# V taken from the input as loaded, rstd multiplied into Wv, and normalised values kept in a ring for the extrema alone

**Profiler page.** The page is one execution under the profiler, slowest core; times in us unless marked ns, Lnnn a source line. Parts: engine busy times, 40 slices in busy tenths (PEclk is TensorE's granted clock), DMA queues, the critical chain, the costliest instruction groups (busy, mean ns, idle before and its releaser), DMA issues.

```text
span 494.9 us, 6812 instructions
## 1 busy us (share of the span) xinstructions
PE 428.0 (86%) x2198; PEld 363.3 (73%) x2198; DVE 377.7 (76%) x623; ACT 218.6 (44%) x318; POOL 109.8 (22%) x145
## 2 busy tenths in 40 slices
PE   0066999998999999996049999999999999999994
PEld 0022444565687777774049999999999999999994
DVE  5689997656368999999896894894895886786761
ACT  1358538774688888885033312411411511521200
POOL 1164000000549898986500000000000000000000
PEclk9997899998999999999569999999999999999999
DMA  8953000114218888889000002003003003003003
GB/s 337 413 214 72 0 0 2 32 32 127 73 32 165 164 166 167 152 152 198 0 0 2 0 24 104 1 1 127 0 0 127 0 0 128 0 0 127 0 0 127
DMA packets 14437, 40.41 MB, mean 82 GB/s; under 512 B 1363, under 2 KB 8150, under 8 KB 14294
## 3 DMA queue, kind: packets, MB, share of 16 engines
q0 software_dynamic: 8400, 15.34, 16.3%
q1 hardware_dynamic: 6022, 24.89, 12.9%
HBM read 30.79 MB, written 9.44 MB: 81 GB/s over the span
## 4 chain that ended last, share of the span: by engine, by line
PE 65%; DVE 9%; ACT 8%; DMA 6%; issue 5%; POOL 3%; SPq 1%; DVEq 0%; ACTq 0%; POOLq 0%
PE psum L805 47%; PE psum L695 11%; DMA xn<-x 3%; DMA table_ring<-inverse 2%; DVE scratch L950 2%; ACT scratch L550 2%; PE psum L677 2%; PE psum L688 2%; PE psum L749 1%; ACT scratch L544 1%; DVE value L976 1%; ACT psum L541 1%; DMA value<-x 1%; PE psum L738 1%; DVE class_max L959 1%
## 5 line engine op out<-in xcount | busy, mean ns | idle before, releaser
L805 PE MATMUL psum<-v_ring,u_w 128*128 128x384 f32 x1296 | 234.5, 343 | 9.0 <-DVE v_ring L1062 9.0
L805 PEld LDWEIGHTS psum<-v_ring,u_w 128*128 128x128 f32 x1296 | 234.2, 189 | 9.0 <-issue 9.0
L628 ACT ACTIVATE v_ring<-v_buf 128x768 fp32r<-128x768 f32 x36 | 30.5, 846 | 106.0 <-PE psum L805 100.1
L749 PE MATMUL psum<-wq_sb,scratch 128*128 128x256 f32 x288 | 72.7, 383 | 1.3 <-ACT scratch L550 1.3
L749 PEld LDWEIGHTS psum<-wq_sb,scratch 128*128 128x128 f32 x288 | 49.5, 190 | 13.5 <-ACT scratch L550 1.3
L695 PE MATMUL psum<-xn,scratch 128*128 128x512 f32 (+1 forms) x120 | 57.1, 623 | 2.3 <-ACT value L512 2.3
L1062 DVE TENSOR_TENSOR v_ring<-v_buf,v_ring 128x768 fp32r<-128x768 f32 x36 | 34.3, 952 | 22.2 <-ACT v_ring L628 22.2
L695 PEld LDWEIGHTS psum<-xn,scratch 128*128 128x128 f32 x120 | 23.0, 200 | 27.3 <-issue 27.0
L876 DVE TENSOR_REDUCE ext<-xn (+1 forms) x24 | 40.1, 1744 | 0.9 <-POOL xn L380 0.6
L383 POOL DMA_DIRECT2D table_ring<-inverse x24 | 20.3, 846 | 85.9 <-PE psum L738 85.6
L635 ACT ACTIVATE odd_b<-psum 128x384 f32<-128x384 f32 x24 | 11.8, 491 | 61.2 <-PE psum L805 61.2
(11 more groups left out here) (104 smaller groups left out, 546.1 us busy)
## 6 DMA issues: line engine op xcount, KB each, us to landing
xn<-x SPq DMA_DIRECT2D x12, 768.0 KB, 12.0
out<-value SPq DMA_DIRECT2D x6, 1536.0 KB, 5.2
value<-x POOLq DMA_DIRECT2D x21, 384.0 KB, 5.4
table_ring<-inverse POOLq DMA_DIRECT2D x24, 288.0 KB, 5.4
region_w<-wconv SPq DMA_DIRECT2D x6, 384.0 KB, 3.2
region_w<-forward SPq DMA_DIRECT2D x1, 1728.0 KB, 19.7
scratch<-x SPq DMA_DIRECT2D x3, 384.0 KB, 4.5
scratch<-wvT SPq DMA_DIRECT2D x1, 256.0 KB, 11.4
```

The lines of the kernel that those rows point to most:

```text
L628: act.activation(split_part(p, 0), transformed(p), ACT.Copy).then_inc(s_hi, 1)
L749: pe.matmul(query_ps[:, d], fq[:, j, a, d * P:(d + 1) * P], wq_sb[:, a, :], start=a == 0, stop=False)
L805: last = pe.matmul(product(p, m).rearrange("p t w -> p (t w)"), u_w[:, n, p, wl, m * P:(m + 1) * P], v_ring[:, p % VS, vl, :, n // 3, n % ...
```

**Old kernel.**

| what | before |
|---|---|
| time, median of 3 runs | 498.42 us (494.4 to 498.48) |
| profiled execution, its time | 496.68 us |
| profiled execution, its span | 494.9 us |
| TensorE busy | 428.0 us (86%) |
| VectorE busy | 377.7 us (76%) |
| ScalarE busy | 218.6 us (44%) |
| GpSimd busy | 109.8 us (22%) |
| chain that ended last, by engine | PE 65%, DVE 9%, ACT 8%, DMA 6%, issue 5%, POOL 3% |
| `v_half` matmuls, 120 records | 57.1 us, 623 ns each |
| extrema, 24 reductions | 40.1 us, 1744 ns each |

**Computes.**

```python
def _gn(v, G=32, eps=1e-5):             # v: 1 x 256 x 96 x 96
    m, s = mean and variance over each group of 8 channels and all pixels
    return (v - m) / sqrt(s + eps)

def _freq_filter(x):                    # per channel
    a = abs(x)
    mn = a.min(pixels); ptp = a.max(pixels) - mn
    q = floor(255.0 * (a - mn) / ptp)
    f = fftshift(fft2(q))
    ... # low frequencies of f, then abs(ifft2(.))

fuse = _gn(x)
fuse_Value = Wv @ fuse + bv             # 256 x 9216, the "V" below
x = x + fuse_Value + fuse_Value * mask  # mask from the filtered, convolved queries
x = x + conv3x3(_gn(x), weight_matrix)
```

**Patch.** V is now computed from `xn` as it was loaded. For that VectorE multiplies rstd of the input channels into the two halves of Wv, and the mean's share is subtracted through the bias: TensorE multiplies the scaled Wv with the mean, and ScalarE writes `bv_centred`. The normalised values go into a ring of three loads in `scratch`, which only the extrema read; the levels take rstd and the mean into their scale and bias. Fourteen chunks of V now run ahead of the loop, through three pairs of banks; ScalarE normalises half 1 between the copies of V. The loop carries six halves of V, one in every third chunk. The loops over chunks and loads on the touched engines are unrolled.

```diff
-VLEAD = 11
-VPAIRS = CHUNKS - 1 - VLEAD
+VLEAD = 14
+VSTEP = CHUNKS // (2 * (CHUNKS - 1 - VLEAD))
+VBANKS = 3
+NSLOTS = 3
+NORM_AFTER = (8, 10, 12, 15, 17, 19)
...
+        normed = scratch[:, 0:NSLOTS * LOADW].rearrange("p (s n) -> p s n", s=NSLOTS)
...
+        bv_centred = fb("bv_centred", [P, HALVES])
...
-        v_first_ps = [psum[:, 2 * c:2 * c + 2] for c in range(LOADW // CHUNK)]
+        v_lead_ps = [psum[:, 2 * c:2 * c + 2] for c in range(VBANKS)]
+        v_mean_ps = psum[:, 7, 64:64 + HALVES]
...
             for c in range(LOADS):
-                v = xn[:, 0, c * LOADW:(c + 1) * LOADW]
-                pool.tensor_scalar(v, v, rstd[:, 0, 0:1], nbias[:, 0, 0:1], ALU.mult, ALU.add).then_inc(s_xn[0], 1)
+                if c >= NSLOTS:
+                    pool.wait_ge(s_ext, 2 * (c - NSLOTS + 1))
+                pool.tensor_scalar(normed[:, c % NSLOTS], xn[:, 0, c * LOADW:(c + 1) * LOADW], rstd[:, 0, 0:1], nbias[:, 0, 0:1], ALU.mult, ALU.add).then_inc(s_xn[0], 1)
...
             def normalise(i):
-                v = xn[:, 1, i * LOADW:(i + 1) * LOADW]
-                act.activation(v, v, ACT.Identity, bias=nbias[:, 0, 1:2], scale=rstd[:, 0, 1:2]).then_inc(s_xn[1], 1)
+                act.wait_ge(s_ext, 2 * (LOADS + i - NSLOTS + 1))
+                act.activation(normed[:, (LOADS + i) % NSLOTS], xn[:, 1, i * LOADW:(i + 1) * LOADW], ACT.Identity, bias=nbias[:, 0, 1:2], scale=rstd[:, 0, 1:2]).then_inc(s_xn[1], 1)
...
-            for i in range(LOADS):
-                normalise(i)
-                if 1 <= i <= LOADW // CHUNK:
-                    for m in range(HALVES):
-                        v_copy(i - 1, m, v_first_ps[i - 1])
-            with act.Fori(LOADW // CHUNK, VLEAD) as c:
-                v_copy(c, 0)
-                v_copy(c, 1)
-            act.wait_ge(s_xn[0], LOADS)
+            act.wait_ge(s_vmean, 1)
+            for m in range(HALVES):
+                act.activation(bv_centred[:, m:m + 1], v_mean_ps[:, m:m + 1], ACT.Identity, scale=-1.0,
+                               bias=bv_sb[:, m:m + 1]).then_inc(s_vbias, 1)
+            act.wait_ge(s_vbias, HALVES)
+            for h in range(2 * VLEAD):
+                v_copy(h // 2, h % 2, v_lead_ps[h // 2 % VBANKS])
+                if h in NORM_AFTER:
+                    normalise(NORM_AFTER.index(h))
             act.wait_ge(s_qz, 2)
-            alternating(act, lambda c, slot, j: levels(c, slot, j, copy=False), 0, 1)
-            alternating(act, levels, 1, VPAIRS + 1)
-            alternating(act, lambda c, slot, j: levels(c, slot, j, copy=False), VPAIRS + 1, PAIRS)
+            for c in range(CHUNKS):
+                levels(c)
+                if c % VSTEP == 0:
+                    v_copy(VLEAD + c // VSTEP // 2, c // VSTEP % 2)
...
-                if v and past(c - 1):
-                    v_half(j + VLEAD, slot)
-                if past(c):
-                    sums(c - 1, 1 - slot, start=isinstance(c, int) and c == 1)
+                if c > 0 and c % VSTEP == 0:
+                    v_half(VLEAD + c // VSTEP // 2, c // VSTEP % 2)
+                if c > 0:
+                    sums(c - 1, 1 - slot, start=c == 1)
...
-            pe.wait_ge(s_xn[1], 1)
-            for c in range(LOADW // CHUNK):
+            pe.wait_ge(s_wvr, 2)
+            pe.wait_ge(s_x[1][0], 16)
+            for c in range(VBANKS):
                 for m in range(HALVES):
                     v_term(c, m, 1).then_inc(s_v, 1)
-            pe.wait_ge(s_xn[0], LOADS)
-            for c in range(LOADW // CHUNK, VLEAD):
-                pe.wait_ge(s_xn[1], c * CHUNK // LOADW + 1)
-                v_half(c, 0)
-                v_half(c, 1)
-            pe.wait_ge(s_xn[1], LOADS)
+                if c == 0:
+                    for m in range(HALVES):
+                        for k in range(HALVES):
+                            last = pe.matmul(v_mean_ps[:, m:m + 1], wv_sb[:, k, m * P:(m + 1) * P],
+                                             gn_t[:, 1, k:k + 1], start=k == 0, stop=k == HALVES - 1)
+                    last.then_inc(s_vmean, 1)
+            for c in range(VBANKS, VLEAD):
...
+                for m in range(HALVES):
+                    pe.wait_ge(s_vout, 2 * (c - VBANKS) + m + 1)
+                    v_term(c, m, 0)
+                    v_term(c, m, 1).then_inc(s_v, 1)
...
+                if layer == 0:
+                    dve.wait_ge(s_wv, 16)
+                    dve.tensor_scalar(wv_sb[:, lo], wv_sb[:, lo], rstd[:, 0, lo:hi], None, ALU.mult).then_inc(s_wvr, 1)
...
+                mark(dve.tensor_tensor(z[0], z[3], rstd[:, 0, a:a + 1], ALU.mult))
...
+                mark(dve.tensor_tensor(z[1], z[3], nbias[:, 0, a:a + 1], ALU.mult))
```

More of the change, by code:

```diff
@@ L284, in build @@
         s_shift, s_sums = sem("shift_ready"), sem("shifted_sums")
+        s_wvr, s_vmean, s_vbias = sem("wv_scaled"), sem("mean_product"), sem("v_bias_ready")
         s_xn = [sem("xn_ready0"), sem("xn_ready1")]
@@ L499, in shifted_sums, with levels @@
                                        func, bias=shift[:, :], accum_out=sums_x[:, k, n:n + 1]).then_inc(s_sums, 1)
-            def levels(c, slot, j, copy=True):
-                if past(c - 1):
+            def levels(c):
+                if c > 1:
                     act.wait_ge(s_quant, 2 * c - 2)
                 for a in range(HALVES):
[L505 to L508, removed]
+                    act.activation(level[:, c % 2, a], xn[:, a, c * CHUNK:(c + 1) * CHUNK], ACT.Abs,
+                                   bias=qz[:, 1, a:a + 1], scale=qz[:, 0, a:a + 1]).then_inc(s_level, 1)
             def v_copy(c, m, banks=v_ps):
                 act.wait_ge(s_v, 2 * c + m + 1)
-                act.activation(value[:, m, bass.ds(c * CHUNK, CHUNK)], banks[:, m],
-                               ACT.Identity, bias=bv_sb[:, m:m + 1]).then_inc(s_vout, 1)
+                act.activation(value[:, m, c * CHUNK:(c + 1) * CHUNK], banks[:, m],
+                               ACT.Identity, bias=bv_centred[:, m:m + 1]).then_inc(s_vout, 1)
             act.wait_ge(s_cst, 16)
@@ L667, in group_sums, with transposes @@
                           start=True, stop=True).then_inc(s_gps, 1)
-            def transposes(c, slot, j, v=True):
-                if v and not past(c - 1):
-                    v_half(j + VLEAD, slot)
+            def transposes(c):
+                slot = c % 2
+                if c == 0:
+                    v_half(VLEAD, 0)
                 pe.wait_ge(s_quant, 2 * c + 2)
-                if past(c - 1):
+                if c > 1:
                     pe.wait_ge(s_qT, c - 1)
@@ L702, in v_term @@
             def v_term(c, m, k):
-                return pe.matmul(v_first_ps[c][:, m], wv_sb[:, k, m * P:(m + 1) * P],
+                return pe.matmul(v_lead_ps[c % VBANKS][:, m], wv_sb[:, k, m * P:(m + 1) * P],
                                  xn[:, k, c * CHUNK:(c + 1) * CHUNK], start=k == 0, stop=k == HALVES - 1)
-            pe.wait_ge(s_wv, 16)
-            pe.wait_ge(s_xn[0], 1)
-            for c in range(LOADW // CHUNK):
+            pe.wait_ge(s_wvr, 1)
+            pe.wait_ge(s_x[0][0], 16)
+            for c in range(VBANKS):
                 for m in range(HALVES):
@@ L711, in _ @@
             group_sums(1, 1, 2)
-            pe.wait_ge(s_xn[1], 1)
-            for c in range(LOADW // CHUNK):
+            pe.wait_ge(s_wvr, 2)
+            pe.wait_ge(s_x[1][0], 16)
+            for c in range(VBANKS):
                 for m in range(HALVES):
                     v_term(c, m, 1).then_inc(s_v, 1)
-            pe.wait_ge(s_xn[0], LOADS)
-            for c in range(LOADW // CHUNK, VLEAD):
-                pe.wait_ge(s_xn[1], c * CHUNK // LOADW + 1)
-                v_half(c, 0)
-                v_half(c, 1)
-            pe.wait_ge(s_xn[1], LOADS)
+                if c == 0:
+                    for m in range(HALVES):
[4 more added lines that the diff above has]
+            for c in range(VBANKS, VLEAD):
+                for a in range(HALVES):
+                    pe.wait_ge(s_x[a][c * CHUNK // LOADW], 16)
+                for m in range(HALVES):
+                    pe.wait_ge(s_vout, 2 * (c - VBANKS) + m + 1)
+                    v_term(c, m, 0)
+                    v_term(c, m, 1).then_inc(s_v, 1)
+            for a in range(HALVES):
+                pe.wait_ge(s_x[a][LOADS - 1], 16)
+            pe.wait_ge(s_vout, 2 * (VLEAD - 1 - (VLEAD - 1) % VBANKS) + 2)
             pe.wait_ge(s_ident, 1)
             pe.wait_ge(s_fwd, 16)
-            alternating(pe, transposes, 0, VPAIRS)
-            alternating(pe, lambda c, slot, j: transposes(c, slot, j, v=False), VPAIRS, PAIRS)
+            for c in range(CHUNKS):
+                transposes(c)
             sums(CHUNKS - 1, 1, stop=True)
@@ L875, in extrema_of @@
                 for j, op in enumerate((ALU.max, ALU.min)):
-                    dve.tensor_reduce(ext[:, j, bass.ds(c, 1)], xn[:, a, bass.ds(c * LOADW, LOADW)], AX.X, op,
```

(5 more changed lines are left out.)

**Predicted.** TensorE bounds the stretch from 37 to 119 us; afterwards ScalarE sets the loop. Levels start at 84.6 us, plus 32.7 us of loop, ends at 117.3, about 1.8 us saved with unrolling: 496.6 us, range 491.5 to 500.5.

**Effect.** Change in run time: +4.0%.

The changed kernel takes 516.12 us (median of 4 runs, 513.94 to 516.8) against 497.2 us for the kernel before (median of 4, 494.4 to 498.48). The ratio is 1.0398, with a 95% interval of 1.0356 to 1.0441: slower by 4%, about 19 us. The predicted 496.6 us (491.5 to 500.5) missed it by 19.5 us.

The account below looks back on a forecast made before the run.

Parts of the forecast that it names:

- the loop's length: Loop over chunks: ScalarE sets it, 29.7 us of work plus some 3 us of drain and waits, 32.7 us against 40.2.
- Its largest term: In the loop: ScalarE's levels, 18 chunks at 1.42 us each, within the 29.7 us of work.
- The slower side: Loop: chunks carrying V cost full TensorE time, mean product delays copies; end near 121.5 us, time 501.5; over 1% slower: 0.10.
- The stage ahead of the loop: Before the loop: V, mean product and last copy let the levels start at 84.6 us, 6.3 us later than before.
- The extrema: VectorE, ahead of the loop: nearly where they were, ending at 76.8 us before; no longer set the levels' start.
- The mean product: Added TensorE work ahead of the loop, allowed 1.5 us.
- V started: Ahead of the loop: TensorE starts the first chunks' second input half at about 37.5 us in place of 38.83.
- its first twelve records: Ahead of the loop: the 7.1 us that follows V's start at 37.5 us in the sum to 83.9 us.
- The intended gain: Loop's end: at about 117.3 us, 1.3 us earlier than before, about 1.8 us with unrolling.
- the unrolling: At the loops' edges: its saving raises the gain from 1.3 us to about 1.8 us.
- Everything behind the loop is as before: From the loop's end to the kernel's end: no change in time.

**Why the prediction was wrong.**

**The main cause.** In the changed loop ScalarE copies a half of V right after the levels of the chunk in which TensorE multiplies that half. ScalarE takes its instructions in order, so the next levels wait until rounding, transposes and the V product of that chunk are done. It stood still for 17.8 us in five waits of up to 4.2 us while being busy for 29.41 us, and the loop took 50.4 us. With only that copy moved two chunks later the loop took 33.0 us, ScalarE waited 1.1 us, and the whole kernel 495.7 us, all of the 4% given back. With only that order put into the kernel before, it went from 496.0 to 537.9 us, measured in one run. "TensorE: Matmul & The Clock Gate" of the Trainium skill, in its section on the array's architectural detail, says that "ACT/DVE are strict FIFO"; the trace agrees: no level was started in the 3.01 us in front of a copy, though its input lay in memory all along.

**The step that failed: the loop's length.** The prediction gave it 32.7 us, ScalarE's work of 18 x 1.42 + 6 x 0.69 = 29.7 us and 3 us on top. The work came out near the sum (29.41 us busy). What was wrong is to take a sum of work for a length: that holds where an engine's next instruction never waits for something that hangs on its own last one. The diff had the lag of two chunks gone (`v_copy(j + (VLEAD - 1), slot)` against a copy of the same chunk's half), and the trace of before had the prices of the new chain: the levels of three chunks, rounding 0.50, transposes 0.62, V 1.77 and a copy of 0.69 a turn. With the copy two chunks later the loop took 33.0 us, near the 32.7: the sum fits an order that the changed kernel didn't have.

**Its largest term was right by luck.** The 1.42 us for the levels of a chunk is twice the recorded length of one, 710 ns, but records of neighbours overlap, and before a chunk's levels took about 1.23 us (eight instructions in 5.00 us, less the overlap). They cost 1.41 now because the change made each one longer, 802 ns against 710, which the prediction didn't foresee. Those with a scale alone stood at 710 or 711 in both kernels that have them, in the two chunks that are unrolled there as in the rest, and those with scale and bias at 802 in all three others. That is about 3.3 us of work more. It is also in the kernel with the late copy, so it isn't the cause of the 19 us; no run shows what that kernel would take without it.

**The slower side was named too small.** The prediction's slower case had each chunk with V costing its full TensorE time and the loop ending at 121.5 us. The measured end was 136.0 us. TensorE's time was not the cost (it was busy for 35.4 of 50.4 us); the cost was the round trip through three engines, 7.93 us for three chunks at full clock, against 5.11 us when the copy is late. Five such turns make 5 x 2.8 = 14 us of the 17.4 us between the two loops. The remaining 3 us lie mostly in turns of 9.05 and 9.08 us in place of 7.93, two turns with 1.1 us each, in each of which the granted clock fell for some 4 us, to 0.66 and 0.65. The same page of the Trainium skill, in "What's actually happening", says that "the default state is throttled, and activity releases the throttle"; the trace agrees in part: the loop before, with TensorE busy for 38.59 of 40.3 us, kept 1.00, and 0.66 was granted right after a stretch in which TensorE was busy for 1.83 of 4 us, but after 1.33 of 3.6 us the clock stayed at 1.00. Why every second turn was spared stays open.

**The stage ahead of the loop was right.** Predicted was a start of the levels at 84.6 us, measured 85.64. The extrema did not set it (78.4 us). The mean product was allowed 1.5 us and took 1.50 in the chain. V started 0.7 us earlier than predicted, but its first twelve records took about 8.8 us in place of 7.1, worked back from the end at 84.93 us: the clock was at 0.50, the level of 1.2 GHz, up to about 44 us, and the first four took 3.78 us.

**The intended gain was small from the start.** The prediction had the loop end 1.3 us earlier than before with the stall out of sight. With the late copy it ends at 118.63 us against 118.55, later start and shorter loop cancelling (7.3 us and 7.2 us), and that kernel's time is that of before: ratio 1.0011. The half microsecond or so granted to the unrolling isn't to be seen in that sum, and no run has the unrolling alone.

**"Everything behind the loop is as before" was off by 1.8 us.** The last V chunk, right behind the loop, took 5.36 us in the chain against 4.46 before and 3.45 with the late copy, at clocks of 0.66, 0.79 and 1.00. In the changed kernel the clock was already at 0.63 in the last 3 us of the loop. That the stall left it so is likely, but not shown, as the kernel before had a full clock in its loop and still lost some behind it.

**What to carry to other kernels.**

When a loop is spread over several engines, write down for every instruction that waits how many steps old the thing is that it waits for; a lag of zero turns the round trip into the period, however much idle time each engine shows. Moving work out of the loop is worth what the engine that then sets the period gives back; here, even with the late copy, that was 7.2 us, as much as the stage ahead grew. Price such a change by the longest closed chain of waits per turn and by each engine's sum of work; the larger one is the period. With the late copy the two were nearly even, 5.11 us of chain and 4.93 of ScalarE's work. And take the cost of back-to-back instructions from the time that several of them took together, not from the length of one record.

**What the runs showed of the hardware.**

I had not expected the clock to fall in so busy a stage. In the kernel before with the same-chunk copy, from 94 to 146 us, no idle stretch of TensorE was above 2.3 us, and it was busy for 36.11 of 52 us, yet the clock was granted at 0.74 and V took 3.0 to 3.5 us in place of 1.79. By my estimate that made 13 of the 42 us by which this kernel was slower.

The ScalarE activation that makes a level, over 128x512 of the input, took 710 or 711 ns with a scale alone (two kernels) and 802 ns with scale and bias (three kernels), each the median of 36 records; the copies of V took 687 ns in the kernels before and after alike.
